# Second convolution: order of stores and loads, and how far ahead the loads are issued

**Trace summary.** One profiled execution on the slowest core, in us unless ns is written; L12 is line 12 of the kernel. 1 busy time (PEld: TensorE's weight loads), 2 busy tenths in 40 slices (PEclk: granted clock), 3 DMA queues, 4 the chain that ended last, 5 costly groups with the idle time before them and its releaser, 6 DMA issues.

```text
span 3181.5 us, 111718 instructions
## 1 busy us (share of the span) xinstructions
PE 2737.9 (86%) x46278; PEld 1088.7 (34%) x46406; DVE 2611.7 (82%) x2855; ACT 1580.5 (50%) x1057; POOL 1198.6 (38%) x950
## 2 busy tenths in 40 slices
PE   2999999999999999999999688888888888888887
PEld 0333433343334333433343233332222322233222
DVE  7778877877787788778874599998888888888887
ACT  0665665566556655665666544443333333333332
POOL 2776676666676676676667200000000000000000
PEclk9999999999999999999999899999999999999999
DMA  7988998898889988998899579999999999999998
GB/s 288 331 309 297 331 327 300 299 332 322 299 302 336 317 300 302 345 314 298 301 327 308 178 323 423 426 414 387 382 377 385 381 382 384 383 384 384 382 386 329
DMA packets 194154, 1079.70 MB, mean 339 GB/s; under 512 B 29280, under 2 KB 29280, under 8 KB 95744
## 3 DMA queue, kind: packets, MB, share of 16 engines
q1 hardware_dynamic: 194048, 1078.73, 91.8%
HBM read 541.74 MB, written 536.87 MB: 339 GB/s over the span
## 4 chain that ended last, share of the span: by engine, by line
PE 38%; DMA 22%; DVE 15%; issue 13%; ACT 4%; POOL 4%; SPq 3%; DVEq 1%; ACTq 0%; POOLq 0%
PE acc L567 17%; DMA xs<-mid 17%; PE acc L549 13%; PE acc L671 5%; DVE xs L934 4%; DVE y L919 4%; DVE bn L714 3%; DMA mid<-y 3%; ACT y L515 3%; DMA xs<-in_x 2%; POOL stage L399 2%; PE acc L686 2%; DVE maxs L806 2%; ACT y L479 1%; PE acc L676 1%
## 5 line engine op out<-in xcount | busy, mean ns | idle before, releaser
L515 ACT ACTIVATE y<-xs,q_bias,q_scale 128x2048 f32 x256 | 536.1, 2094 | 838.5 <-DMA xs<-mid 719.6
L567 PE MATMUL acc<-stage,w 32*32 32x512 f32 x23808 | 871.1, 598 | 63.7 <-PE acc L567 61.0
L671 PE MATMUL acc<-stage,w 128*128 128x512 bf16 x2944 | 731.3, 400 | 178.3 <-DVE xs L934 166.4
L403 POOL TENSOR_TENSOR stage<-xs,cst 128x2056 f32<-128x2056 f32 x224 | 804.6, 3612 | 56.7 <-PE acc L567 55.1
L806 DVE TENSOR_REDUCE maxs<-squared 128x2048 f32 (+1 forms) x256 | 582.7, 2276 | 266.3 <-ACT squared L484 266.3
L549 PE MATMUL acc<-stage,w 64*32 64x512 f32 x12288 | 713.8, 601 | 53.5 <-issue 32.7
L479 ACT ACTIVATE y<-acc,y_bias 128x2048 f32<-128x2048 f32 x256 | 503.4, 1967 | 469.5 <-DMA mid<-y 203.5
L934 DVE SCALAR_TENSOR_TENSOR xs<-acc,out_scale,xs 128x1024 f32 (+1 forms) x512 | 642.5, 1279 | 65.5 <-PE acc L686 62.6
L714 DVE BATCH_NORM_STATS2 bn<-xs 128x6 f32<-128x512 f32 x1024 | 625.7, 679 | 59.6 <-DMA xs<-in_x 52.0
L484 ACT ACTIVATE squared<-y,minus_mean 128x2048 f32<-128x2048 f32 x256 | 512.7, 2003 | 189.4 <-DVE maxs L806 172.3
L567 PEld LDWEIGHTS acc<-stage,w 32*32 32x32 f32 x23808 | 392.3, 103 | 528.2 <-issue 462.2
(11 more groups left out here) (100 smaller groups left out, 560.9 us busy)
## 6 DMA issues: line engine op xcount, KB each, us to landing
xs<-in_x SPq DMA_DIRECT2D x256, 1028.0 KB, 9.1
xs<-mid SPq DMA_DIRECT2D x256, 1024.0 KB, 14.2
out<-xs SPq DMA_DIRECT2D x256, 1024.0 KB, 12.3
mid<-y SPq DMA_DIRECT2D x256, 512.0 KB, 7.5
mid<-y SPq DMA_DIRECT2D x256, 256.0 KB
mid<-y SPq DMA_DIRECT2D x512, 128.0 KB
edges<-in_ends SPq DMA_DIRECT2D x16, 128.5 KB, 6.2
squared<-in_w_int SPq DMA_DIRECT2D x1, 864.0 KB, 4.7
```

The lines of the kernel that those rows point to most:

```text
L403: copied = nc.gpsimd.tensor_tensor(stage[:, c % PLACES, :], xs[:, slot_of(c, odd), :], one.to_broadcast([P, G * WP]), ALU.mult)
L515: nc.scalar.activation(y[:, u % 2, :], xs[:, j * RING + u, 0:CW], ACT.Identity, scale=q_scale[:, bass.ds(b, 1)], bias=q_bias[:, bass.ds(b, ...
L567: made = nc.tensor.matmul(acc[quadrant(2 - 2 * (q // 2) + (h ^ t % 2)), at:at + W], w32[quadrant(r), (3 + dx) * T:(4 + dx) * T], rows[:, d ...
L671: nc.tensor.matmul(acc[:, at(a)], w8[:, tap:tap + P], far(a)[:, dx:dx + W], start=(dx == 0), stop=(dx == 2))
```

**Starting point.**

- median of 3 runs: 3191.23 us (3188.92 to 3193.71)
- profiled execution, its own time: 3183.28 us
- its span: 3181.5 us
- PE, DVE, ACT, POOL busy, share of the span: 86%, 82%, 50%, 38%
- mean rate of the DMA engines: 339 GB/s over the span
- chain that ended last, largest parts: PE 38%, DMA 22%, DVE 15%

**Computes.**

```python
x = x + _L0_conv_ref(_gn(x), L0_conv_w_experts, L0_conv_bias, L0_conv_fc_w, L0_conv_fc_b)
x = x + _L1_conv_ref(_gn(x), L1_conv_weight_int8, L1_conv_scale_weight, L1_conv_bias)

# inside _L1_conv_ref (ACTBIT = 8, n = 127)
scale_input = jnp.max(jnp.abs(x_cl)) / 2.0 ** (ACTBIT - 1)
x_q = jnp.round(jnp.clip(x_cl / scale_input, -n, n))
acc = lax.conv_general_dilated(x_q, w_hwio, window_strides=(1, 1), padding=((1, 1), (1, 1)), ...)
out = acc * (scale_input * scale_weight) + bias
```

**Patch.** SyncE takes the chunks of an image two at a time: both stores, then both loads. The load issued beside chunk k is that of chunk k + 10 (AHEAD1 - 1) instead of k + 7, into the place of chunk k - 6, and waits until the store of chunk k - 6 has landed. Each kind of transfer has eight semaphores instead of four. The program of SyncE for an image is written out for all 16 chunks, and ScalarE's loop takes eight chunks a turn instead of four.

```diff
-AHEAD1 = 7
+AHEAD1 = 11
+
+RING1 = 8
...
-        mid_in = sems("mid_in", RING)
-        out_sent = sems("out_sent", RING)
+        mid_in = sems("mid_in", RING1)
+        out_sent = sems("out_sent", RING1)
...
-                def step1(b, j, u, loads):
-                    n = b * KC + j * RING + u
-                    sp.wait_ge(out_done, 2 * n + (2 + AHEAD))
-                    sp.dma_start(out[b, j * RING + u], xs[:, j * RING + u, 0:CW]).then_inc(out_sent[u], 16)
-                    if loads:
-
-                        place = (u + 1) % RING
-                        sp.wait_ge(out_sent[place], 16 * (b * (KC // RING) + j + (u + 1) // RING))
-                        k = j * RING + u + AHEAD1
-                        sp.dma_start(xs[:, k % KC if isinstance(k, int) else k, 0:CW],
-                                     mid_chunks[b * KC + j * RING + (u + AHEAD1)]).then_inc(mid_in[(u + AHEAD1) % RING], 16)
-
                 def image1(b, first_image, last_image):
-                    with sp.Fori(0, KC // RING - 2) as j:
-                        for u in range(RING):
-                            step1(b, j, u, not first_image)
-                    for j in range(KC // RING - 2, KC // RING):
-                        for u in range(RING):
-                            own = j * RING + u + AHEAD1 < KC
-                            step1(b, j, u, not first_image if own else not last_image)
+
+                    for u in range(0, KC, 2):
+                        for k in (u, u + 1):
+                            sp.wait_ge(out_done, 2 * (b * KC + k) + (2 + AHEAD))
+                            sp.dma_start(out[b, k], xs[:, k, 0:CW]).then_inc(out_sent[k % RING1], 16)
+                        for k in (u, u + 1):
+                            if not first_image if k + AHEAD1 - 1 < KC else not last_image:
+                                behind = k + AHEAD1 - 1 - KC
+                                sp.wait_ge(out_sent[behind % RING1], 16 * (b * (KC // RING1) + behind // RING1 + 1))
+                                sp.dma_start(xs[:, behind % KC, 0:CW],
+                                             mid_chunks[b * KC + (k + AHEAD1 - 1)]).then_inc(mid_in[behind % RING1], 16)
...
                 def scaled(b, j, u, first_image):
-                    n = b * KC + j * RING + u
+                    n = b * KC + j * RING1 + u
                     if not first_image:
-                        act.wait_ge(mid_in[u], 16 * (b * (KC // RING) + j + (1 - KC // RING)))
+                        act.wait_ge(mid_in[u], 16 * (b * (KC // RING1) + j + (1 - KC // RING1)))
```

More of the change, by code:

```diff
@@ L344, in _ @@
                 image1(B - 1, False, True)
-                for u in range(RING):
-                    sp.wait_ge(out_sent[u], 16 * (N // RING))
+                for u in range(RING1):
+                    sp.wait_ge(out_sent[u], 16 * (N // RING1))
             @block.gpsimd
@@ L509, in scaled @@
                 def scaled(b, j, u, first_image):
-                    n = b * KC + j * RING + u
+                    n = b * KC + j * RING1 + u
                     if not first_image:
-                        act.wait_ge(mid_in[u], 16 * (b * (KC // RING) + j + (1 - KC // RING)))
+                        act.wait_ge(mid_in[u], 16 * (b * (KC // RING1) + j + (1 - KC // RING1)))
                     act.wait_ge(q16_done, n + (AHEAD - 1))
-                    nc.scalar.activation(y[:, u % 2, :], xs[:, j * RING + u, 0:CW], ACT.Identity,
+                    nc.scalar.activation(y[:, u % 2, :], xs[:, j * RING1 + u, 0:CW], ACT.Identity,
                                          scale=q_scale[:, bass.ds(b, 1)], bias=q_bias[:, bass.ds(b, 1)]).then_inc(scaled_done, 1)
@@ L520, in _ @@
                 act.wait_ge(first_in, 16 * KC)
-                with act.Fori(0, KC // RING) as j:
-                    for u in range(RING):
+                with act.Fori(0, KC // RING1) as j:
+                    for u in range(RING1):
                         scaled(0, j, u, True)
                 with act.Fori(1, B) as b:
-                    with act.Fori(0, KC // RING) as j:
-                        for u in range(RING):
+                    with act.Fori(0, KC // RING1) as j:
+                        for u in range(RING1):
                             scaled(b, j, u, False)
```

**Predicted.** The prediction took the second convolution to be bounded by its transfers from about 1.9 ms on. From 3191 us it took off 12 us for the edges and 18 us for the order, giving 3161 us, range 3098 to 3198.

**After the run.** New time over old: 0.9694, so faster.

The kernel takes 3093.51 us after the change (3093.12 to 3094.37, 3 runs) against 3191.23 us before: a ratio of 0.9694, 95% interval 0.9672 to 0.9716. That is 97.7 us less. The profiled execution took 3093.12 us, its span is 3091.2 us.

The account below looks back on a forecast made before the run.

Parts of the forecast that it names:

- Bounded by its transfers, 426 GB/s early and 382 later: Second convolution from about 1.9 ms: transfers bound it, 426 GB/s early, 382 to 389 from 2.1 ms, 5.48 us a chunk.
- Where the engines are already at a share of 0.98, ten ahead alone doesn't raise the steady rate: Second convolution's steady stretch: loads ten chunks ahead instead of seven lengthen the queue, but alone don't raise the rate.
- the edges: Second convolution's start and end: loads begin and end about three chunks earlier, gaining 15 us at most, 12 us taken.
- Up to 88 us between the two paces; the order may bring back a fifth, 18 us: After 2.1 ms, some 195 chunks: closing the gap from 5.48 to 5.03 us gives 88 us; pairing gains 18 us.
- The queue is never short, since a load lands 14.3 us after its issue: Second convolution from 2.1 ms: the queue always holds work, as loads land after 14.3 us against 12.0 us early on.
- The opposite case: Second convolution: pairs and deeper queue cut the rate 2% to 375 GB/s, 3200 us; chance of over 0.2% slower 0.14.

**Why the prediction was wrong.**

The main cause of the 97.7 us is the depth of the loads. Before, each load of the second convolution was issued seven chunks ahead of the chunk just stored, now up to ten. With a store and a load by turns as before, and only the depth raised to ten, the kernel took 3092.5 us against 3093.51 us with the whole change and 3191.23 us before. With the same new semaphores and loops and the depth left at seven it took 3185.6 us.

**"Bounded by its transfers, 426 GB/s early and 382 later": right as a reading, wrong in what it was taken for.** The prediction took 382 GB/s for what the DMA engines could do in the steady state, because their share was 0.98. They could do 413 to 426 with the same order and the same addresses. At a median of 309 ns for a packet of 8 KB and 16 packets a chunk on each engine, a chunk costs an estimated 4.94 us, and VectorE asks for one every 4.92 us (in the kernel with less traffic, stores at 1953.22 and 1997.49 us, nine chunks apart). Supply and demand are almost equal.

**"Where the engines are already at a share of 0.98, ten ahead alone doesn't raise the steady rate": this is the step that failed.** The forecast put the edges at 12 us and left nothing for the depth in between. What the runs showed is a race between a growing lag and the cover, that is, how late a load may land before VectorE has to wait for it:

- The landing time of a load grows while the rate is full, with ten ahead by turns from 14.7 us in the stretch from 2100 us to 24.5 us in that from 2500 us. That is 9.8 us in 400, or 2.4%. One of the 16 parts of a transfer makes all of it: the other fifteen still land within 10 us. So this part needs an estimated 4.92 x 1.024 = 5.04 us a chunk, and 5.04 us is also the pace to which the kernel after the change settles (stores at 2953.08 and 2993.39 us, eight chunks apart).
- By turns, the full rate ends when the landing time has used up the cover: at about 2110 us and 14 us with seven ahead, at about 2300 us and 19 us with eight, at about 2540 us and 24 us with nine. The steps of 5 us are a chunk each. The times follow: 3185.6, 3157.8, 3140.1 and, with ten, 3092.5 us.
- Once the cover is gone VectorE waits, and by turns the pace goes to 5.48 us a chunk. The packets of 8 KB then take 336 ns in the mean in place of 310, as 7.3% of them take over 450 ns. This is the part of the loss that a share of 0.98 hid.
- The demand decides whether the race is lost at all. With seven ahead, and 1/32 of the second convolution's traffic left out by storing only half of every eighth chunk, the landing time stayed at 10 us to the end, and the kernel took 3081.0 us.

The size follows from this. After 2110 us about 69 chunks ran at 4.92 us and some 125 at 5.04 us instead of 5.48: 69 x 0.56 + 125 x 0.44 = 94 us, against 90.3 us between the two profiled executions and 97.7 us between the medians.

The Trainium skill's page "Perfetto Trace Analysis", in the section "Identifying the Most-Contended Engine", says to judge DMA by HBM utilization instead of by occupancy, as 16 engines make occupancy misleading. This trace agrees as far as occupancy goes: a share of 0.98 to 1.01 in both kernels, with 382 and 426 GB/s behind it.

**"Up to 88 us between the two paces; the order may bring back a fifth, 18 us": the gap came out near its size, and was given to the wrong part.** It was taken from 5.03 us a chunk, for which the rows gave no source: 2 x 1.049 MB at 426 GB/s make 4.92 us. The kernel after ran at 4.92 and then at 5.04 us, so that 88 us is close by luck. The forecast said that the order could not be the whole cause, since the early stretch had the full rate with strict alternation. That same fact spoke against 382 GB/s being a limit, and the prediction didn't follow it to the depth. At ten ahead the order adds nothing (3093.5 against 3092.5 us). At seven ahead pairs (two stores, then two loads) took 3168.6 us against 3185.6 us by turns, 0.5%, although half of their loads are issued a chunk later.

**"Earlier loads at the edges, 12 us": wrong, they gave next to nothing.** The first load was issued 9 us earlier, at 1853.8 instead of 1862.7 us, but VectorE was 98% busy there in both kernels. The store of the 41st chunk was issued at 2015.0 us before and at 2016.0 us after. At the end, the lead grew by 4.6 us over the last 15 chunks, less than the 15 x 0.44 = 6.6 us of the difference in pace.

**"The queue is never short, since a load lands 14.3 us after its issue": wrong.** A late landing says that the slowest part is behind. It says nothing about the others: before, 14.3 us for the last part stood beside 9.2 us for the fifteenth, and 16 times between 2700 and 2900 us fewer than 12 packets were under way. The median of 12.0 us for the early stretch also hid a trend, from 9.6 us at 1900 to 14.1 us at 2100 us. Five rows by time, in place of two medians, would have shown that the lag grew steadily and that the rate fell when it hit something.

**The opposite case, a steady rate of 375 GB/s and 3200 us,** didn't occur in any run.

Four things stay open. Which engine moves the late part, whether it is always the same one, and why it is slow, the runs don't show. The Trainium skill's page "DMA: Bandwidth & Descriptors", section "Latency and other measured facts", has two of the engines usually slower in traces, and its best guess at the cause holds only for transfers that GpSimd issues; here all are issued by SyncE, and no run here shows which engine lags.

Second, why the packets get longer once the cover is gone. That engines run out of work and start again explains it in part at most. Before, the long packets began at 2143 us, and the first stretch with fewer than 12 packets under way came at 2180 us. With eight ahead by turns only 7 of 21 bursts of long packets followed such a stretch between 2700 and 2900 us, at the same mean of 337 ns. And the late part of each transfer landed 12 to 14 us after the issue, while the next transfers were issued about every 5.5 us, so that its engine should have had work all the time. Yet its pace too went to 5.48 us.

Third, what the order does once the cover is gone. In pairs half of the loads are issued a chunk later, so with up to ten ahead half of them have the cover of nine. Their landing time stopped at 24.4 us, where nine ahead by turns fell to 383 GB/s; in pairs the rate stayed at 415. At seven ahead, too, pairs moved 393 GB/s and turns 383. So pairs may keep the better rate after the cover is used up. No run takes this apart from the other half of the loads, which have ten chunks.

Fourth, whether ten ahead by turns would fall too in a longer kernel. Its landing time stopped at about 27.7 us without a fall. At that point SyncE's own issue of a load took longer, as its row shows, between 2600 and 2900 us (duration ns min/median/max); the second row is the kernel after the change, in pairs:

```profile
L330 SPq DMA_DIRECT2D xs<-mid x59: 837/2017/4705, 2603.7 to 2896.1; - x59
L332 SPq DMA_DIRECT2D xs<-mid x60: 354/596/1550, 2606.0 to 2898.9; - x60
```

With ten ahead by turns, the same instruction took 349 ns between 2000 and 2050 us. The issue is held back at this depth, which may be what keeps the lag from growing by turns; no run isolated it.

**What to carry to other kernels.**

Where transfers and compute are within a few per cent of each other, draw the time from issue to landing against time, not as one median. If it grows steadily and the rate drops when it has come to the time that the tiles ahead cover, try more tiles ahead or a few per cent less traffic; here either brought back nearly the whole drop. Where the trace has the landing of each part, look whether all parts are late or only one. A DMA share near 1 is no proof of a bandwidth limit; compare the rate with the best stretch of the same pattern and look at the packets' durations. And a wait of a feeding engine for loads (ScalarE's, 422 us in the fast kernel too) costs nothing as long as the engine that sets the pace doesn't wait for it.

**What the runs showed of the hardware.**

- The 16 parts of a transfer don't stay in step. At full load, 426 GB/s, one part fell behind by 2.4% of the time (landing after 14.7, then 24.5 us, 400 us later, against 9.7 us for the fifteenth part); at 3.1% less traffic it didn't fall behind at all (10.0 against 9.8 us).
- In the slow stretches by turns (383 GB/s) packets of 8 KB took 336 ns in the mean in place of 310, some of them 606 ns in place of 309. With the loads seven ahead, 48 of 54 bursts of such packets began 1.6 to 2.5 us after the start of a stretch with fewer than 12 packets under way, but with eight ahead only 7 of 21 followed one. With nine ahead the first such stretch came at 2584 us, after the full rate had ended, and there were 14 between 2700 and 2900 us; with ten ahead by turns there was none.
- A load's issue on SyncE, 349 ns early in the kernel, took a median of 2.0 us when the loads were ten chunks ahead by turns and landed after 27 us.
